# The last fifteen routed tiles of a mixture-of-experts kernel, 256 and 128 rows in alternation

### Which function is being tuned?

```python
x = L0_attn_x                                   # 8 x 512 x 256, 4096 rows
xn = _layernorm(x)
x = x + attention(xn) + ffn(xn)                 # linear attention; then, for the ffn, with xf = xn's rows:
gates = softmax(relu(xf @ Wr1 + br1) @ Wr2 + br2)
tg, ti = top_k(gates, 2); tg = softmax(tg / 2)  # two experts of eight for each row
out = silu(xf @ Ws1 + bs1) @ Ws2 + bs2          # one shared expert for all rows
for e in range(8):
    h = silu(xf @ We1[e] + be1[e]) @ We2[e] + be2[e]
    out = out + sum(tg * (ti == e))[:, None] * h
```

### What was edited?

Tiles 0 to 23 stay as they are. Of the last fifteen tiles, 24, 26, ..., 38 are double and 25, 27, ..., 37 single: the same eight double and seven single tiles as before, with the same columns of the list, in another order. All double ones among them now use the buffers of even parity, the single ones those of odd parity; a single tile's two halves take banks 0 and 1 of `UP_B` always. TensorE no longer reads the single tiles' numbers two at a time within down layers: it reads one number ahead of each up layer of a double tile, and one ahead of the down layer that stands before a single tile's up layer. The waits of all engines are counted anew.

```diff
+MIX = NT - 2 * NSG - 1
+def is_single(j):
+    return MIX < j < NT and (j - MIX) % 2 == 1
+def column(j):
+    if j < MIX:
+        return 2 * j
+    return 2 * NP + (j - MIX) // 2 if is_single(j) else 2 * (MIX + (j - MIX) // 2)
...
+            def scatter_at(j):
+                q, c = j % 2, column(j)
+                for h in range(1 if is_single(j) else 2):
+                    k = (j if h == 0 else pairs_ahead(j)) + (N1 + 3)
+                    pool.wait_ge(sc_st, pieces_ahead(j) * 16 + 16 * h)
+                    pool.wait_ge(y_ev, j + (N1 + 3))
...
+            for j in range(MIX - 4, NT):
                 if j + 4 < NT:
-                    gather_single(j + 4)
-                if j < NP:
+                    gather_at(j + 4)
+                if j < MIX:
                     scatter(j // 2, j % 2)
                 else:
-                    scatter_single(j)
+                    scatter_at(j)
...
-            for j in range(NP - 4, NP):
-                if j + 1 < NP:
-                    ahead = expert_of(j + 1)
-                    expert_up(j + 1, (j + 1) % 2, (j + 1) // 2, ahead)
-                else:
-                    single_up(NP)
-                down(j + N1, j % 2, e4, between=single_experts)
-                e4 = ahead
-            for j in range(NP, NT):
+            e4s = {MIX - 2: expert_at(MIX - 2)}
+            for j in range(MIX - 2, NT):
                 if j + 1 < NT:
-                    single_up(j + 1)
+                    if not is_single(j + 1):
+                        e4s[j + 1] = expert_at(j + 1)
+                    up_at(j + 1, e4s[j + 1])
                 else:
-                    closing_up(N2, 1, 0, after_single=True)
-                down(j + N1, j % 2, single_e4[j - NP], row_halves=(0,))
+                    closing_up(N2, 1, 0)
+                if is_single(j + 2):
+                    e4s[j + 2] = expert_at(j + 2)
+                if is_single(j):
+                    down(j + N1, 1, e4s[j], row_halves=(0,))
+                else:
+                    down(j + N1, j % 2, e4s[j])
```

More of the change, by code:

```diff
@@ L373, in _ @@
             base_back(7)
-            with sp.Fori(1, NP // 2) as g:
+            with sp.Fori(1, MIX // 2) as g:
                 for q in range(2):
                     rows_T(g * 2 + q, q, g)
-            for j in range(NP, NT):
-                rows_T(j, j % 2, j // 2, pair=False)
+            for j in range(MIX, NT):
+                rows_T(j, j % 2, j // 2, pair=not is_single(j))
             def closing_rows(g, u):
@@ L547, in _ @@
                 scatter(0, q, first=(q == 0))
-            with pool.Fori(1, NP // 2 - 2) as g:
+            with pool.Fori(1, MIX // 2 - 2) as g:
                 for q in range(2):
@@ L572, in _, with gather_at @@
-            for j in range(NP - 4, NT):
+            def gather_at(j):
+                q, c, n = j % 2, column(j), 1 if is_single(j) else 2
+                pool.wait_ge(xt_in[q], landed(j - 2) * 16 + 32)
+                pool.tensor_copy(idxc[:, q, 0:n], list_i[:, c:c + n]).then_inc(idx_d[q], 32)
+                pool.wait_ge(idx_d[q], j // 2 * 32 + 32)
+                for h in range(n):
+                    pool.indirect_dma_start(
+                        out=xg[:, q, h, :], out_offset=None, in_=rows_d[:, :],
+                        in_offset=bass.IndirectOffsetOnAxis(ap=idxc[:, q, h:h + 1], axis=0)).then_inc(xg_in[q], 16)
@@ L796, in expert_tile, with expert_at @@
                 silus(j + N1, q, act.value_load(et[0:1, 2, ds(j * 2, 1)], min_val=0, max_val=8 * E))
[L798 to L801, removed]
+            def expert_at(j):
+                eb = act.value_load(et[0:1, 2, column(j):column(j) + 1], min_val=0, max_val=8 * E)
+                if is_single(j):
+                    silus_single(j + N1, eb)
+                else:
+                    silus(j + N1, 0, eb, after_single=(j > MIX))
+            with act.Fori(0, MIX // 2) as g:
                 for q in range(2):
                     expert_tile(g * 2 + q, q)
-            for j in range(NP, NT):
-                expert_single(j)
-            silus(N2, 1, 0, after_single=True)
+            for j in range(MIX, NT):
+                expert_at(j)
+            silus(N2, 1, 0)
             silus(N2 + 1, 0, 0)
@@ L1245, in _, with expert_tile @@
             dve.wait_ge(bsum_done, 2)
-            def expert_tile(j, q, ahead=h_parts, first=False):
-                ahead(j + (N1 + 1), 1 - q)
+            def expert_tile(j, q, first=False):
+                h_parts(j + (N1 + 1), 1 - q)
                 ev = dve.value_load(et[0:1, 0, ds(j * 2, 1)], min_val=0, max_val=E)
@@ L1265, in _ @@
                 expert_tile(u, u, first=True)
-            with dve.Fori(1, NP // 2 - 1) as g:
+            with dve.Fori(1, MIX // 2) as g:
                 for q in range(2):
                     expert_tile(g * 2 + q, q)
-            expert_tile(NP - 2, 0)
-            expert_tile(NP - 1, 1, ahead=h_parts_single)
-            for j in range(NP, NT):
-                expert_single(j)
+            for j in range(MIX, NT):
+                expert_at(j)
             def weigh(dst, u, late, f4, s):
@@ L1587, in expert_down @@
                 down(j + N1, q, expert_of(j))
-            with pe.Fori(0, NP // 2 - 2) as g:
+            with pe.Fori(0, MIX // 2 - 1) as g:
                 for q in range(2):
```

99 lines of the change are left out of this document (47 added, 52 removed).

### Where does the old version spend its time?

How to read it: one execution, slowest core, us unless ns; L and a number is a source line. 1 busy time by engine, 2 the same in 40 slices (tenths; PEclk the granted TensorE clock), 3 DMA queues, 4 the chain that set the end, 5 groups by cost and what they waited for, 6 DMA issues and landing times.

```text
span 695.8 us, 19791 instructions
## 1 busy us (share of the span) xinstructions
PE 686.1 (99%) x6424; PEld 595.8 (86%) x6425; DVE 365.0 (52%) x730; ACT 396.0 (57%) x825; POOL 221.1 (32%) x327
## 2 busy tenths in 40 slices
PE   7999999999999999999999999999999999999997
PEld 6777777888898888888888888888888888888886
DVE  7788888698977633323323323323323322247666
ACT  5777776686775754554554544644644635455542
POOL 1000004111114345545445445445444434221110
PEclk9999999999999999999999999999999999999999
DMA  7467766764754823223223223223223123348764
GB/s 255 176 229 236 251 211 235 229 200 150 250 194 140 175 76 83 75 68 83 75 68 83 75 68 83 74 69 80 74 66 83 55 55 77 107 132 279 240 188 177
DMA packets 75351, 96.09 MB, mean 138 GB/s; under 512 B 43952, under 2 KB 52272, under 8 KB 75184
## 3 DMA queue, kind: packets, MB, share of 16 engines
q1 hardware_dynamic: 61056, 49.28, 24.0%
q0 software_dynamic: 14256, 46.28, 21.3%
HBM read 58.04 MB, written 28.18 MB: 124 GB/s over the span
## 4 chain that ended last, share of the span: by engine, by line
PE 88%; DVE 7%; ACT 2%; issue 1%; DMA 0%; DVEq 0%; SPq 0%; ACTq 0%
PE bank L1519 38%; PE bank L1483 34%; PE bank L1494 3%; PE bank L1387 2%; PE bank L1361 2%; PE bank L1410 2%; PE bank L1369 2%; PE bank L1399 1%; PE bank L1349 1%; PE bank L1341 1%; PE bank L1355 1%; DVE hidden_parts L1129 1%; DVE weight_stage L1278 1%; DVE normed L877 1%; ACT normed_parts L612 0%
## 5 line engine op out<-in xcount | busy, mean ns | idle before, releaser
L1519 PE MATMUL bank<-expert_weights,hidden_parts 128*128 (+1 forms) x2472 | 278.8, 273 | 0.6 <-DVE hidden_parts L1129 0.5
L735 ACT ACTIVATE hidden<-bank,b_columns 128x256 f32<-128x256 f32 x384 | 160.6, 473 | 198.4 <-PE bank L1483 195.7
L1519 PEld LDWEIGHTS bank<-expert_weights,hidden_parts 128*128 128x128 f16 x2472 | 240.1, 98 | 30.6 <-DVE hidden_parts L1129 0.8
L1483 PE MATMUL bank<-tile_rows_T,expert_weights 128*128 128x256 f16 x2304 | 259.4, 273 | 0.0
L1483 PEld LDWEIGHTS bank<-tile_rows_T,expert_weights 128*128 (+1 forms) x2304 | 225.0, 98 | 26.4
L1129 DVE SCALAR_TENSOR_TENSOR hidden_parts<-hidden,hidden_parts 128x512 f16<-128x512 f32 x192 | 127.5, 690 | 166.1 <-ACT hidden_parts L740 166.1
L740 ACT ACTIVATE hidden_parts<-hidden 128x512 f16<-128x512 f32 x192 | 116.1, 633 | 0.0
L539 POOL DMA_INDIRECT expert_out_scratch<-y_rows,scatter_rows x64 | 71.9, 1123 | 53.6 <-POOL scatter_rows L535 53.6
L523 POOL DMA_INDIRECT tile_rows<-rows_scratch,gather_rows x64 | 66.2, 1035 | 39.8 <-POOL gather_rows L518 24.5
L1151 DVE SCALAR_TENSOR_TENSOR y_rows<-bank,b_rows 128x512 f32<-128x512 f32 x32 | 22.1, 692 | 82.5 <-PE bank L1519 82.5
L535 POOL COPY scatter_rows<-list_places 128x1 int32 (+1 forms) x64 | 13.2, 206 | 84.1 <-DMA expert_out_scratch<-y_rows,scatter_rows 42.6
(11 more groups left out here) (192 smaller groups left out, 557.1 us busy)
## 6 DMA issues: line engine op xcount, KB each, us to landing
weight_stage<-in_wts POOLq DMA_DIRECT2D x25, 512.0 KB, 5.1
expert_weights<-in_x SPq DMA_DIRECT2D x15, 512.0 KB, 5.3
rows_scratch<-normed_parts SPq DMA_DIRECT2D x8, 512.0 KB, 2.9
rows_T_scratch<-normed_T SPq DMA_DIRECT2D x8, 512.0 KB, 6.8
base_scratch<-expert_weights SPq DMA_DIRECT2D x8, 512.0 KB, 4.3
tile_rows_T<-rows_T_scratch SPq DMA_DIRECT2D x16, 256.0 KB, 4.0
weight_stage<-base_scratch SPq DMA_DIRECT2D x16, 256.0 KB, 4.0
expert_rows<-expert_out_scratch POOLq DMA_DIRECT2D x8, 512.0 KB, 5.9
```

Source lines behind the costliest of these rows:

```text
L735: ins = A(hb[:, k, i * TILE:(i + 1) * TILE], bank[UP_B[k]][:, i * TILE:(i + 1) * TILE], ACT.Silu, bias=b1s[:, ds(eb + (2 * k + i), 1)], sc ...
L1483: ins = mm(bank[UP_B[k]][:, i * TILE:(i + 1) * TILE], Wt[:, ds(e4 + c, 1), a, col:col + P].rearrange("p a n -> p (a n)"), xt[:, q, 2 * m + ...
L1519: ins = mm(bank[Y_B[q]][:, h * C:(h + 1) * C], hs[:, q, a, i, h * P:(h + 1) * P], Wt[:, ds(e4 + (2 + i // 4), 1), m, i % 4 * C:(i % 4 + 1) ...
```

### How fast was the old version?

| | |
|---|---|
| time, median of 3 runs | 699.05 us (697.64 to 703.43) |
| time of the profiled execution | 697.65 us |
| its span, first to last instruction | 695.8 us |
| TensorE busy | 686.1 us, 99% |
| VectorE, ScalarE, GpSimd busy | 52%, 57%, 32% |
| single tiles' up layers (L1494) in the chain that ended last | 3.5% |

### What did the forecast say?

The prediction took TensorE's own pace to bound the kernel, 99% busy. The profiled 697.65 us less 4.70 us for the single up layers gave 692.95 us, plus 0.5 us a median of 693.5 us, range 691.3 to 698.9.

### Did it help?

New time over old: 0.9943, so faster.

The changed kernel takes 694.76 us (median of 12 runs, 693.67 to 698.96) against 698.40 us (median of 12, 697.62 to 703.43): a ratio of 0.9943, interval 0.9924 to 0.9963. Its profiled execution took 694.38 us, its span 692.8 us. TensorE's share and its granted clock, in every slice of both profiles the upper of its two levels, are as they were the earlier trace rows; only its busy time has gone down, by 3.6 us.

A forecast was written before the change was run, and what follows sets the result against it.

The forecast's parts named there:

- The bound and the mechanism: TensorE's own pace counts; single up layers run at 56 ns a matmul, then 84 ns once the sequencer's lead is used.
- lead: How far TensorE's sequencer is ahead of the array: 4 matmuls before a slow single up layer, 14 or more before fast.
- The price of a read: One table read on TensorE's sequencer, under 0.44 us or 0.76 us; hidden by the lead, costing the array nothing.
- The single up layers: Seven layers of tiles 25 to 37, 2.945 us each, 20.62 us against 25.32 us: a gain of 4.70 us.
- The waits on other engines: TensorE's waits for other engines stay covered; double tiles' low parts ready 2.9 us behind their up layer, 2.7 us left.
- The end: Closing work before tile 49's down layer: VectorE starts as late as before, slack shrinks from 7.6 to 2.9 us, nothing paid.
- the case of a partly lost lead: Rival: reads cost the single up layers part of their lead, 3.24 us each, gain 2.6 us, 695.1 us; chance 0.12.
- Only the 24 matmuls right ahead count: Rival: single up layers of tiles 27 to 37 stay slow at 3.89 us, 698.6 us in all; chance 0.10.
- the 81 ns of the Trainium skill: Contrary rule: any single up layer takes 48 x 81 ns = 3.9 us wherever it stands, seven make 27.2 us.
- Reads exposed on the array: Rival: each of the 15 table reads costs TensorE's array 0.6 us, single layers stay slow, 707.6 us; chance 0.05.
- The sum: Whole kernel: 697.65 - 4.70 = 692.95 us for an execution like the profiled one; median put 0.5 us above, at 693.5.

The follow-up runs named there:

- `b_fixed`: Kernel before, with the seven single tiles using expert 1's weights at a fixed address, so without address settings: 696.70 us against 697.87 us in single executions.
- `b_split`: Kernel before, with single up layers in halves of 24 matmuls alternating with 12 down-layer matmuls (tiles 33 to 38): tile 22's down to tile 48's up layer 143.98 us.
- `a_early`: Changed kernel, with the seven single tiles' numbers read once ahead of tile 24, none ahead of the down layers before single up layers: 703.90 us.
- `a_load`: Changed kernel, with two table reads instead of one ahead of the down layer before each single up layer: tile 22's down to tile 48's up layer 143.66 us.
- `b_load`: Kernel before, with one more table read ahead of the down layer of each of the single tiles 33 to 38: 702.61 us.

### Why was the prediction right, and where it was off?

*The bound and the mechanism* held: TensorE's own pace, two speeds within a layer, a lead that matmuls of 256 columns build. `b_fixed`, `b_split` and the sequencer's records show it. The lead of a slow layer, put at 4 matmuls, is 0.5 us by the sequencer's rows, about 5 matmuls of 109 ns.

*The price of a read* is the step that missed. The prediction said that it "is not recorded", and that is wrong: the trace of before has the sequencer's instructions under the line that reads the table, about 0.3 us for the read and 0.15 us for its settings. I bounded it by 0.44 us, or 0.76 us if the lead was 7, and took it as cheap. It is 0.69 us where it lies open, above the first bound and under the second, and in the changed kernel the next settings start about 1.0 us after the read at 562.8 does.

*The single up layers* were put at 2.945 us each, the full lead, a gain of 4.70 us. They measured 3.06 us on average, a gain of 3.92 us. The 0.78 us between them is the mis-sized term: with the read out of the way (`a_early`) 1.02 us come back. The argument for the full lead, that tiles 32 and 33 also stood behind a read and 24 matmuls, left out that those 24 set no addresses, which the sequencer's order showed. The prediction had the case of a partly lost lead as a rival at a gain of 2.6 us; the truth lies between the two, nearer to the forecast.

*The waits on other engines* came out as reckoned: a double tile's low parts are ready (598.86 + 1.29) - 597.17 = 3.0 us behind its up layer, forecast 2.9.

*The end* has 5.2 us of slack, forecast 2.9: the second piece of tile 38 followed the first after 3.33 us and not 4.15, and TensorE was 3.1 us ahead of before there and not 4.7.

*The rivals.* "Only the 24 matmuls right ahead count" is what the kernel would do with one more read (`a_load`), not with one. That every such layer takes the 81 ns of the Trainium skill fell with the result itself (2.86 to 3.20 us a layer, not 3.9) and with `b_fixed`. Reads exposed on the array were not seen in the changed kernel.

*The sum.* 692.95 us was forecast for the profiled execution, 694.38 us came: 0.78 us of the lead and 0.85 us of an opening that varies, less 0.2 us, most of it outside the span. The median was put at 693.5 us and is 694.76 us, 3.6 us below that of before, where 5.5 us were forecast; of that gap 0.65 us is the median of before itself, 699.05 us over three runs and 698.40 us over twelve.

### What carries over to other kernels?

Where an engine is busy all the time, compare its pace in equal layers: two speeds within one layer mean that something ahead of the array ran dry, and the first row of the sequencer's own instructions against the layer's first matmul gives the lead in us. Count what the sequencer must do for each matmul (address settings, reads, waits) against the array's time, spread short matmuls among long ones in runs that the lead covers, and put register reads behind work that needs no settings. Here two halves of 24 did better than one run of 48, and one read too many took the whole gain.

### What did the runs show of the hardware?

- An address setting from a register takes 46 ns of TensorE's sequencer; with two for three matmuls it hands out one matmul each 84 ns. Without any, 56 ns a matmul of 128 columns was held for whole layers, 24 matmuls of 256 columns between them.
- The lead of the sequencer reached 1.8 us, some 17 matmuls of 109 ns, and no more (ahead of tile 32's up layer before, of the down layer at 564.65 in the changed kernel and of the up layer at 527.89 in `a_early`).
- A read of a number costs 0.65 to 0.7 us of the sequencer where nothing hides it; its own row is 0.30 us there and in most places, but 0.48 to 0.55 us in five of the changed kernel's six reads between a double up layer and a single down layer. Why that is stays open: in `b_load` it is 0.30 us right behind an up layer's settings too.
- Nine reads in a row, 0.65 us apart, stopped the array for 4.16 us. The granted clock fell to the lower level about 2 us into the pause and came back about 4.7 us after the matmuls had started again; that made the next layer 7.55 us in place of 5.24.
- Programs that are the same up to tile 22 reached its down layer between 469.67 and 475.41 us; nearly all of the spread is there at the first routed tile's down layer, which starts between 239.11 and 244.82 us.
